# A graph network kernel: 192 of 1568 edge tiles fetched by one-hot matmuls after a sort on the chip, 8-node tiles, joined evictions in the build

## The diff under test

The first 192 edge tiles (`REGION`) lose their gather. Their source rows lie in `X` on the chip, and TensorE takes them out by one-hot matmuls. For that the edges of the region are sorted by the class of their source, seven classes of seven node blocks, so that a tile of 128 edges needs seven matmuls (against 49). The sort is done in the time of the dense layers: VectorE marks classes and members and finds ranks (at pass 0 and 1 of layer 0), TensorE adds up the ranks, GpSimd scatters the records, 16 bytes each, to HBM with 192 indirect DMAs and loads them back sorted, and TensorE transposes them in layer 1. Each class has room for 30 tiles, 210 in all; three make a group, 70 groups.

In the relational layer 86 steps of 16 gathered tiles remain (1376 gathers). In 70 of them a group is done beside: TensorE spreads the source numbers over the partitions (`source_rows`), VectorE makes one-hots of 3 x 7 blocks, TensorE multiplies them with `X` (`sources`, 21 matmuls), ScalarE copies the rows, VectorE makes a matrix of 8 x 44 columns for each of the three wide tiles, and three more units go through the two banks of the sums. `SPAN` falls to 8, so that the matrix of a step is two instructions of 512 columns, a quarter's eviction 256, and the bases 128 columns wide (260 with a group). The output no longer goes to `X` but to a buffer of its own, and its chunks 0 and 1 come late, since sorted edges of the region end there.

In the build, `GROUP` is 8: one eviction takes two banks, 98 x 1024. ScalarE scales 10 of 16 windows. The counting row is read from a PSUM bank, and TensorE doesn't wait for the flag.

```diff
-GROUP = 4
+GROUP = 8
-BY_ACT = 9
+BY_ACT = 10
-SPAN = 16
+SPAN = 8
+REGION = 192
+CLASSES = 7
+CLASS_TILES = 30
+PER = 3
+WIDE = 44
+GROUP_AT = {1 + q + q // 10: q for q in range(GROUPS)}
+STEPS = (TILES - REGION) // RING
...
+for step in range(STEPS):
+    parts = [("tile", q) for q in range(4)]
+    if step in GROUP_AT:
+        parts[3:3] = [("wide", 0), ("wide", 1)]
+        parts.append(("wide", 2))
+    UNITS += [(step, kind, i) for kind, i in parts]
...
+            pool.wait_ge(s_r4, 4)
+            pool.wait_ge(s_pos, 1)
+            for t in range(REGION):
+                pool.indirect_dma_start(rec2_d, bass.IndirectOffsetOnAxis(ap=SLOT[:, t:t + 1], axis=0), R4[:, t, :], None).then_inc(s_scat, 16)
+            pool.wait_ge(s_scat, 16 * REGION)
+            pool.dma_start(SORTED, rec2_d[0:SLOTS, :].rearrange("(q n) a -> q (n a)", q=GROUPS)).then_inc(s_sorted, 16)
...
-            for t in range(TILES):
-                q = t // 4
-                if t % 4 == 0 and q >= 8:
-                    pool.wait_ge(s_u, q - 7)
+            for t in range(REGION, TILES):
+                n, i = divmod(t - REGION, 4)
+                if i == 0 and n >= 8:
+                    pool.wait_ge(s_u, UNIT[(n - 8) // 4, "tile", n % 4] + 1)
...
-                    nc.scalar.activation(ST[0:M1, n % 3, (g % 4) * 512:(g % 4) * 512 + 512], bank(g % 5)[0:M1, :], ACT.Copy).then_inc(s_ev, 1)
+                    nc.scalar.activation(ST[0:M1, n % 3, q * GROUP * P:(q + 1) * GROUP * P],
+                                         PS[0:M1, q * GROUP * P:(q + 1) * GROUP * P], ACT.Copy).then_inc(s_ev, 1)
...
-                    if g >= 5:
-                        pe.wait_ge(s_ev, g - 4)
+                    if g >= 2:
+                        pe.wait_ge(s_ev, g - 1)
...
+                        if l == 0 and p == 0 and k == 40:
+                            members_ranked()
+                        if l == 0 and p == 0 and k == 43:
+                            columns_ranked()
+                        if l == 1 and p == 1 and k == 40:
+                            sorted_transposed()
...
+            def source_rows(q):
+                if q:
+                    pe.wait_ge(s_st2, q)
...
+                nc.tensor.matmul(bank(3, PER * P), ident[0:GROUPS, q:q + 1].to_broadcast([GROUPS, P]), SRCN, start=True, stop=True).then_inc(s_srow, 1)
+
+            def sources(q):
+                pe.wait_ge(s_st2, q + 1)
+                if q:
+                    pe.wait_ge(s_gc, q)
+                for c in range(PER):
+                    for j in range(CLASS_BLOCKS):
+                        last = nc.tensor.matmul(bank(2, D, c * D), ST2[q % 2][:, c, j, :], X[:, q // GROUP_CLASS * CLASS_BLOCKS + j, :],
+                                                start=(j == 0), stop=(j == CLASS_BLOCKS - 1))
+                last.then_inc(s_gs, 1)
+
+            def sums(s, u):
+                step, kind, i = u
+                n = UNIT[u]
+                if n >= 2:
+                    pe.wait_ge(s_uc, n - 1)
...
+                    pe.wait_ge(s_gc, q + 1)
+                    pe.wait_ge(s_c2, q + 1)
+                    nc.tensor.matmul(bank(n % 2, WIDE_BASIS), G2[q % 2][:, i, :], C2[q % 2][:, i, :, :].rearrange("p b j -> p (b j)"),
+                                     start=True, stop=True).then_inc(s_u, 1)
...
-                nc.vector.tensor_tensor(S2[:, half, :], iota[:].unsqueeze(1).to_broadcast([P, BATCH, P]),
+                nc.vector.tensor_tensor(S2[:, half, :], bank(4, P).unsqueeze(1).to_broadcast([P, BATCH, P]),
...
+            sorting = {(0, 30): classes, (0, 34): members, (0, 45): ranks, (1, 20): overfull, (1, 24): based, (1, 28): placed, (1, 32): slots}
...
+                for c in range(PER):
+                    last = nc.vector.tensor_tensor(ST2[q % 2][:, c, :, :], bank(3, P, c * P).unsqueeze(1).to_broadcast([P, CLASS_BLOCKS, P]),
+                                                   NODE[:, first:first + CLASS_BLOCKS].unsqueeze(2).to_broadcast([P, CLASS_BLOCKS, P]), ALU.is_equal)
```

More of the change, by code:

```diff
@@ L435, in weighted @@
                     act.wait_ge(s_hot, n + 1)
[L436 removed]
+                for i in (range(0, 4), range(4, BY_ACT))[q]:
                     v, r = n * BATCH + i, n % 2 * BATCH + i
@@ new lines, in sources @@
+            def sources(q):
[12 more added lines that the diff above has]
+                    pe.wait_ge(s_uc, n - 1)
+                if kind == "tile":
+                    pe.wait_ge(s_c, 2 * s + i // 2 + 1)
+                    quarter = 4 * s + i
+                    pe.wait_ge(s_gath[quarter % 8], 64 * (quarter // 8 + 1))
+                    for j in range(4):
+                        t = quarter * 4 + j
+                        last = nc.tensor.matmul(bank(n % 2, BASIS, j * BASIS), G[:, (REGION + t) % 32, :],
+                                                C[s % 2][:, 4 * i + j, :, :].rearrange("p b j -> p (b j)"), start=True, stop=True)
+                    last.then_inc(s_u, 1)
+                else:
+                    q = GROUP_AT[s]
+                    pe.wait_ge(s_gc, q + 1)
+                    pe.wait_ge(s_c2, q + 1)
+                    nc.tensor.matmul(bank(n % 2, WIDE_BASIS), G2[q % 2][:, i, :], C2[q % 2][:, i, :, :].rearrange("p b j -> p (b j)"),
+                                     start=True, stop=True).then_inc(s_u, 1)
@@ new lines, in additions @@
+            def additions(s):
+                heads = [(table[0:1, REGION + s * RING:REGION + (s + 1) * RING], HEAD_MAX, SPAN, 0)]
+                if s in GROUP_AT:
+                    q = GROUP_AT[s]
+                    heads.append((TABLE2[:, PER * q:PER * (q + 1)], HEAD2_MAX, WIDE, RING * SPAN))
+                n = added(s - 1) if s else 0
+                for values, most, span, first in heads:
+                    bases = nc.values_load_multi_w_load_instructions(
+                        values, engines=(mybir.EngineType.DVE,), min_val=0, max_val=most,
+                        skip_runtime_bounds_check_because="the table is clamped where it is made")[1]
+                    if first == 0:
+                        dve.wait_ge(s_w, s + 1)
+                    for i, base in enumerate(bases):
+                        a = reprT[:, bass.ds(base, span)]
+                        if n:
+                            dve.wait_ge(s_add, n)
+                        nc.vector.tensor_tensor(a, a, bank(4 + s % 2, span, first + i * span), ALU.add).then_inc(s_add, 1)
+                        n += 1
```

487 lines of the change are left out of this document (360 added, 127 removed).

## The computation

```
def sage(x, w, W, b):                       # run twice, with W1, b1 and W2, b2
    agg  = segment_sum(x[dst] * w[:, None], src)
    mean = agg / max(segment_sum(w, src), 1e-12)[:, None]
    return relu(concat([x, mean], 1) @ W.T + b)

h = sage(sage(x, ...), ...);  x = layernorm(x + h / max(norm(h), 1e-12))

hsrc = x[src];  coef = w_comp[etype]        # 8 bases for 32 relations
msg  = sum over b of (hsrc @ weight[b]) * coef[:, b][:, None]
node = relu(segment_sum(msg * edge_weight1, dst) + bias)
out  = layernorm(x + node)
```

## Where the time went without the edit

| | us |
|---|---|
| median of three runs | 4493.53 (4492.7 to 4495.42) |
| the profiled execution | 4497.27 |
| its span in the trace | 4495.5 |
| preparation | 58.8 |
| build | 941.2 |
| dense layers 0 and 1 | 585.3 and 575.0 |
| relational layer | 2247.3 |
| tail | 40.9 |

### Profiler output for the unedited kernel

How to read it: one execution, slowest core, us unless ns; L and a number is a source line. 1 busy time by engine, 2 the same in 40 slices (tenths; PEclk the granted TensorE clock), 3 DMA queues, 4 the chain that set the end, 5 groups by cost and what they waited for, 6 DMA issues and landing times.

```text
span 4495.5 us, 45696 instructions
## 1 busy us (share of the span) xinstructions
PE 3097.8 (69%) x15623; PEld 2308.1 (51%) x15623; DVE 2151.1 (48%) x3675; ACT 1257.1 (28%) x3392; POOL 1987.7 (44%) x1634
## 2 busy tenths in 40 slices
PE   4888888879999999999544444555544444555544
PEld 4777777775544455444334444444444444444443
DVE  8999999986666620111222323233233232332333
ACT  6999999980000000000011111111111111111111
POOL 4135683720000000000266666666666666666664
PEclk7999999999999999999767777766667667666676
DMA  6666666668788778888411111111111111111111
GB/s 189 168 175 175 178 171 178 173 169 291 243 272 284 250 253 283 289 271 271 144 45 46 48 46 49 49 46 48 46 48 49 46 48 47 49 49 46 49 48 34
DMA packets 448460, 602.90 MB, mean 134 GB/s; under 512 B 36093, under 2 KB 369827, under 8 KB 448227
## 3 DMA queue, kind: packets, MB, share of 16 engines
q1 hardware_dynamic: 395651, 490.50, 35.4%
q0 software_dynamic: 52576, 109.42, 9.4%
HBM read 432.82 MB, written 166.96 MB: 133 GB/s over the span
## 4 chain that ended last, share of the span: by engine, by line
PE 30%; another core or an unknown queue 29%; DVE 29%; issue 6%; DVEq 3%; ACT 2%; DMA 0%; POOL 0%; ACTq 0%; SPq 0%; POOLq 0%
PE PS L643 23%; DVE arena L823 8%; DVE arena L821 7%; DVE XT L956 4%; DVE arena L827 3%; DVE arena L944 2%; PE PS L690 2%; ACT arena L520 1%; PE PS L682 1%; DVEq L956 1%; DVE arena L930 1%; PE PS L620 1%; DVEq L948 1%; DVEq L941 1%
## 5 line engine op out<-in xcount | busy, mean ns | idle before, releaser
L393 POOL DMA_INDIRECT arena<-x_table,rec x1568 | 1493.7, 953 | 2038.6 <-DMA x_table<-X 1284.1
L682 PE MATMUL PS<-arena 128*128 128x128 f32 x3136 | 559.4, 337 | 1074.9 <-issue 923.2
L682 PEld LDWEIGHTS PS<-arena 128*128 128x128 f32 x3136 | 502.4, 242 | 1110.8 <-issue 883.4
L944 DVE TENSOR_TENSOR arena<-PS,arena 128x512 f32<-128x512 f32 x392 | 243.4, 683 | 1364.5 <-remote 1245.7
L582 PE MATMUL PS<-arena 128*98 128x128 f32 x6272 | 781.4, 279 | 159.7 <-issue 92.0
L582 PEld LDWEIGHTS PS<-arena 128*98 128x98 f32 x6272 | 707.1, 167 | 231.1 <-issue 126.7
L520 ACT ACTIVATE arena<-PS 128x512 f32<-128x512 f32 x392 | 223.7, 596 | 1921.4 <-remote 1456.4
L373 POOL DMA_INDIRECT arena<-edge_records,idx x25 | 446.0, 17840 | 390.0 <-PE PS L553 364.4
L438 ACT ACTIVATE arena<-arena 128x98 f32<-128x98 f32 x1764 | 554.7, 373 | 66.1 <-DVE arena L821 63.7
L643 PE MATMUL PS<-arena,X 128*128 128x512 f32 (+1 forms) x1274 | 523.0, 570 | 10.9 <-DMA arena<-adjacency 10.9
L643 PE MATMUL PS<-arena,H 128*128 128x512 f32 (+1 forms) x1274 | 519.2, 569 | 0.0
(11 more groups left out here) (130 smaller groups left out, 1301.2 us busy)
## 6 DMA issues: line engine op xcount, KB each, us to landing
arena<-adjacency SPq DMA_DIRECT2D x294, 768.0 KB, 4.2
adjacency<-arena SPq DMA_DIRECT2D x196, 784.0 KB
arena<-adjacency SPq DMA_DIRECT2D x98, 832.0 KB, 4.4
arena<-x_table,rec POOLq DMA_INDIRECT x1568
out<-X SPq DMA_DIRECT2D x12, 256.0 KB
x_table<-X SPq DMA_DIRECT2D x10, 256.0 KB, 4.1
edge_records<-H SPq DMA_DIRECT2D x1, 2304.0 KB
arena<-in_dst SPq DMA_DIRECT2D x1, 774.0 KB
```

Of the source, the lines that this page charges most:

```text
L393: pool.indirect_dma_start(G[:, t % 32, :], None, x1_d, bass.IndirectOffsetOnAxis(ap=SRC[:, t:t + 1], axis=0)).then_inc(s_gath[q % 8], 16)
L682: last = nc.tensor.matmul(bank(q % 2, P, i * P), G[:, t % 32, :], C[s % 2][:, 4 * q + i, :, :].rearrange("p b j -> p (b j)"), start=True, ...
```

## Measured

Change in run time: -4.0%.

The changed kernel takes 4309.76 us (median of four runs, 4304.43 to 4324.86), against 4493.11 for the kernel before: a ratio of 0.9597, 95% interval 0.9579 to 0.9616. The medians differ by 183 us. The profiled execution of after is the slowest of its four, 4324.86 us with a span of 4323.1, so the spans differ by 172.4 us only; the forecast for them was 159.

The account below looks back on a forecast made before the run. GpSimd's gathers plus pauses for TensorE's late completions were taken to bound the relational layer. Relational -171, build -5, dense layers +13 and +4 gave -159 from 4497.3, 4338; less 3.7 to the median, 4335 us, range 4200 to 4600.

Parts of the forecast that it names:

- The loop that bounds the stage: Relational layer: GpSimd gathers until its ring needs a late completion, then pauses; 19.97 us of gathers plus 2.98 a step.
- late completions: Relational layer: TensorE's completions reach other engines 5 to 12 us late while GpSimd gathers; a pause releases all at once.
- gathers alone are no sufficient cause: Argued from an earlier row: with GpSimd gathering at 53.10 us, ScalarE takes TensorE's result at 53.20, at once.
- Pauses of a group step: Relational layer: 1.5 pauses of 2.98 us, a group step of 24.4 us, stage -171 us; chance 0.45.
- One pause in a group step: Rival, relational layer: a group step costs one pause as now, stage 1974 us, time 4230; chance 0.28.
- Three pauses, 28.9 us: Slower rival, relational layer: late completions chain in two banks, stage 2391 us, time 4648; chance 0.17.
- Late scatters: Rival, dense layers: scatters slower than 1.54 us each leave TensorE waiting for sorted records, time 4446; chance 0.10.
- Build: Build stage: one window moved from VectorE to ScalarE saves 21 us at best; -5 us taken, in -20 to +15.
- ScalarE's bound: Build: joined evictions give back 0 to 78 us, ScalarE comes to 874 to 952 us and may bound, losing 11.
- Dense layers: Both layers: the sort's small matmuls on TensorE +13 us, VectorE's sorting and the scatters +4, in 0 to 20.

Follow-up runs that it names:

- plain transfers: Kernel before, the relational layer's 1568 indirect gathers replaced by plain loads of 128 whole rows: 3195.5 us issued by SyncE, 3186.8 us by GpSimd.
- products ahead: Changed kernel with the 21 one-hot products made and copied at the end of the step before their group step: 4711.7 us.
- The four other orders: Changed kernel, products moved: behind the second quarter 4264.9 us, behind all quarters 4916.9, to the end of the step before 4711.7, in three parts 4479.6.
- steps without groups: Changed kernel with the 70 groups left out of the relational layer, all 86 steps plain, part of the result missing: 4213.6 us.
- products behind all quarters: Changed kernel with all four quarters of a group step first, then products and source row, then the three wide units: 4916.9 us.
- plain by GpSimd: Kernel before, GpSimd issuing a plain transfer of 128 whole rows for each of 1568 tiles instead of the indirect gather: 3186.8 us.
- half rows: Kernel before, GpSimd's 1568 gathers fetching rows of half the length (256 bytes), same number of gathers and rows: 4489.1 us.
- one break: Kernel before, GpSimd writing 1900 zeros per partition to a dead buffer once in 16 gathers: 4503.8 us, ratio 1.0026.
- rows by SyncE: Kernel before, SyncE loading 128 rows per tile by plain transfer, GpSimd issuing nothing in the relational layer: 3195.5 us.
- seven other versions: Changed kernel's variants keeping its dense layers and scatters: groups left out, four orders of the products, counting row from SBUF, ScalarE scaling 9 windows; layer 0 599.6 to 608.0 us.
- behind the second quarter: Changed kernel with the 21 products, source row and their copy behind a group step's second quarter instead of its first: 4264.9 us, ratio 0.9489 to before.
- 9 windows: Changed kernel with ScalarE scaling 9 of 16 windows again and VectorE 7, joined evictions kept: first dense matmul at 1009.9 us, 17.6 later.

## Review

### Why the prediction was right, and where it was not

*The loop that bounds the stage* was read rightly: gathers at 1.25 us, plus pauses. The plain transfers show how much hangs on it: without the indirect gathers the stage takes 947 us instead of 2247. What the prediction called late completions was half of the matter; TensorE's own matmuls slow down too (0.70 us a record). It had argued from the earlier trace rows that gathers alone are no sufficient cause. That row lies 0.1 us behind the start of a gather that follows an idle time. In the relational layer, too, TensorE is prompt at first: with the products ahead the slow stretch begins 11.4 us after the end of the last pause (median of 64), in the changed kernel 11.3 us (69). So the row could not decide it.

*Pauses of a group step*, the term that decided, came to the right size by two errors that cancel. The prediction had 1.5 pauses of 2.98 us, 4.47 in all, a step of 24.44 us. Measured are two pauses of 2.1 us above the usual 0.30 us (332.3 us in 155) and 24.25 us on average from step 4 to 75. So the size was luck. Its reason for the value, that the chain after a pause holds a little more, is not what happened: the second pause is a wait for a quarter queued behind the 21 products. The four other orders show that TensorE's work was not a measure: with the same work they took 4265 to 4917 us.

*The rivals.* One pause in a group step was not reached, but is the price of the steps without groups (4213.6 us, where the rival had 4230). Three pauses, 28.9 us, was not this order's case; the orders with the products behind all quarters (32.1 us a step) or ahead (29.5) went that way, by a long pause rather than by three. Its mechanism, the products pushing later units out of the prompt time, is what the two timelines show.

*Late scatters* did not happen. The line:

```profile
L505 POOL DMA_INDIRECT sorted_records<-arena x192: 968/1519/2536, 1259.7 to 1605.9; - x192
```

One came every 1.81 us (346.2 us from the first to the last), and all were done at 1606, long before the 1863 at which they are wanted. What did not carry over are the 14.81 us of the earlier trace rows, taken from the build and put beside VectorE's additions. A reason that fits the rows, but was not tested, is VectorE's load: in the build it is busy 930 of 941 us, in layer 0 391 of 585. The exclusion that the Trainium skill states (SBUF — State Buffer, section SBUF: two separate sides) agrees with the build, where it went away with one of the two SBUF operands, 14.28 to 0.947 us.

*Build:* -24.4 for -5 between the two profiles, more than the "21 at best" that was to be VectorE's whole saving. A part of it belongs to the profile of before. Two gathers of records took 90.24 us there, and VectorE stood for both, 6.9 us in all:

```profile
565.46 90.24 POOL L373 DMA_INDIRECT arena<-edge_records,idx  x1 [13.42 <-PE PS L553]
...
658.36 0.30 DVE L804 TENSOR_SCALAR arena<-arena,vwin 128x128 f32<-128x128 f32 x1 [3.49 <-DMA arena<-edge_records,idx]
...
925.87 0.30 DVE L804 TENSOR_SCALAR arena<-arena,vwin 128x128 f32<-128x128 f32 x1 [3.42 <-DMA arena<-edge_records,idx]
```

Three other traces of the same build (plain by GpSimd, half rows, one break), whose longest gather took 14.82 us, have no such wait and reach the first dense matmul at 1007.3 to 1008.6; the trace with the rows by SyncE has a gather of 90.26 us, and that matmul at 1016.9. Against them the changed build, at 990.3 to 993.0, saves some 16. The mis-sized step is ScalarE's bound: the joined eviction takes 1.015 us for two of 0.585, so ScalarE got back 61 us, in the upper part of the 0 to 78, and did not hold VectorE up (busy 300.0 of 300 us from 600 to 900).

```profile
L575 ACT ACTIVATE arena<-PS 98x1024 f32<-98x1024 f32 x392 | 397.8, 1015 | 5.3 <-remote 2.7 <-PE PS L741 2.3 <-issue 0.2
```

Handing one window back costs 17.6 us, about the whole gain.

*Dense layers:* +29.3 for +17 between the two profiles, but here the forecast was good and the profile of after is not typical. From the first dense matmul to the first gather it takes 1219.9 us; the seven other versions with the same dense layers take 1206.8 to 1215.2, with a median of 1208.4, and five traces of the layers before 1190.7 to 1191.6. That is +17 to 18. The matmuls of the sort were sized well (4.1 and 8.35 us in layer 0 and 2.2 for the transposes in layer 1, for 13 in all). Not foreseen was a clock term that comes in some executions only. TensorE's rows around the sort:

```profile
1115.26 0.28 PE L791 MATMUL PS<-ones,H 128*128 128x1 f32 x2
...
1119.08 0.37 PE L792 MATMUL PS<-ones,H 128*64 128x1 f32 x2
1119.38 11.19 PE L836 MATMUL PS<-arena,X 128*128 128x512 f32 x24
```

and two windows there (us, busy PE, PEld, DVE, ACT, POOL, granted clock, DMA, GB/s):

```profile
1120.00:1130.00 10.00, 10.00 (x23) 5.12 (x22) 2.42 (x2) 0.00 (x0) 0.00 (x0) 0.77 0.37 108
1130.00:1145.00 15.00, 15.00 (x62) 9.95 (x61) 6.67 (x7) 0.00 (x0) 0.00 (x0) 1.00 0.42 145
```

Here, behind 4.1 us of one-column matmuls, the granted clock is 0.77 of 2.4 GHz, that is partly at its lower level of 1.2, and 24 dense records take 11.19 us, where the same 24 take 8.55 elsewhere. In four of the nine traces with these matmuls (no groups, behind the second quarter, ahead, 9 windows) the granted clock stays at 1.00 there. So these matmuls alone do not bring the drop; what does stays open. Of the +24.1 of layer 0 in this execution, 12.45 are the sort's matmuls, 2.6 this drop, 0.95 the first 24 records of the layer (11.57 for 10.62 before), and 4.9 waits of TensorE for the loads of the matrix, of which before had none; 3.2 are not attributed. The scatters' share is open: where the clock fell, layer 0 takes 603.4 to 609.8 us with them and 601.8 without, which leaves 1.6 to 8.0 us for them, around the 4 of the forecast. In layer 1 the transposes take 2.2 of the +5.2; of the rest, 2.8 stand between the last dense matmul and the first gather in this trace, and six of the seven others have none of it.

### What to carry to other kernels

Where an engine is let go only in pauses of another, price a new unit of work by what it stands in front of, not by its busy time: the same 21 matmuls gave 4265 or 4917 us by their place in the step. Before an order is tuned around such a loop, replace its transfer by a plain one of the same size once: it shows in one run what the loop costs, here 1300 of 4490 us. Before a few microseconds of a stage are given a cause, look how much that stage differs between executions of the same code: here layer 0 and the build of before each did by some 10 us. And a term that one instruction's busy time bounds (the joined eviction) is better bounded from what a copy of that shape costs than from nothing to everything.

### What was not expected of the hardware

GpSimd's indirect gathers from HBM slow down TensorE, which has no part in them: from some 11 us after a pause on, one weight load or matmul in 0.70 us or a multiple of it (one matmul record in 0.7 to 2.1 us), and a completion 14 us late (3017.9 to 3032.35), until the gathers stop for 2 to 3 us. Half the bytes change nothing (4489.1 us), and plain transfers by GpSimd, through the same queue and at 112 GB/s for 48, don't do it (3186.8 us). The 192 indirect scatters beside the dense matmuls, one in 1.81 us, didn't either: TensorE was busy 342 of 347 us there. By which path the gathers act on TensorE stays open, as does whether a slower pace of gathers or a larger ring avoids it; none of these was tried.
